# Four cross-attention layers on one core: first-layer masks as matrix products, values of two heads per product, stacks loaded by halves of the heads

## The chip, the cores and the metric

The kernel runs on one core of a Trainium2 chip. The time is that of the device for one launch, in microseconds. TensorE runs at one of two clock levels, 1.2 and 2.4 GHz; the profile gives the granted clock as a share of the higher one.

## What is computed

Eight sequences of 256 tokens with 256 features each go through four cross-attention layers, one after the other. Each layer has its own weights; the context (64 tokens of 256 features per sequence) is the same for all. In words:

```
layer 0: q = x Wq, k = ctx Wk, v = ctx Wv   (32 query heads of 8, 8 key heads; additive mask 256 x 64)
         a = softmax(q k^T / sqrt(8) + mask) v ;  x = layernorm(x + a Wo)
layer 1, 2: keys and values from [x ; ctx] (16 heads of 16, 320 keys; integer key mask)
         a = softmax(q k^T / 16 + mask) v ;  x = x + a Wo, rmsnorm, MLP 256-1024-256 with gelu, residual
layer 3: layernorm(x) gives q, ctx gives k and v (16 heads of 16, 64 keys; boolean key mask)
         a = softmax(...) v ; x = x + a Wo, layernorm, MLP, residual
```

Everything is float32. In this input the additive mask is all zeros and no bias differs from zero.

## The kernel before

**Stages.** One sequence of one layer is a unit, 32 in all. Its work has four stages: A (load the tokens, transpose, q, k and v, split q and k into three bf16 terms, write these to DRAM, load them back as a stack), S (scores by token, their maximum per token and head, the negated maxima put back into the stack), O (transposed scores, exponential, values), M (transposes back, division, output projection, norm, MLP). `AHEAD = {"A": 2, "S": 1, "O": 0, "M": -1}`: in a period, A of sequence k+2, S of k+1, O of k and M of k-1 run side by side. So a sequence passes through four periods.

**Order.** `TIMES` gives each step a place in a period of 65 units; `whole_order` sorts all steps of all sequences by it, and every engine and the queue of SyncE carries out its own in this order. Every wait is on a semaphore and holds up all that stands behind it on its engine.

**The stack.** Two SBUF tiles, `stacks`, one for even and one for odd sequences. Six terms of the queries and of the keys lie below each other in the partitions, row 96 holds the key mask (zeros in the first layer) and rows 97 and 98 the negated maximum in two bf16 parts against ones in the keys, so that one bf16 product gives score, mask and maximum. `load` (SP, L1439 to L1473) waits until the values of the sequence before the last are done, then issues, in the first layer, three mask DMAs, and in all layers one for the mask row, three for the queries and six for the keys. `scores` (L701 ff.) waits for all of them before its first product. ScalarE's `fill` (L885) writes zeros and ones into the whole stacks at the start.

**First layer's mask.** VectorE adds it to each score tile of eight heads (L1125) before the maximum (L1132), and to each transposed tile of four heads (L1159) before the exponential (L982). There are eight tiles of either kind per sequence.

**Values.** `values` (L773) multiplies the exponentials of one head by a weight tile of 32 columns (values, ones for the sum, padding), four heads side by side in a group; the first layer has eight groups per sequence, the others four. VectorE copies each group out (L1168), TensorE transposes it (L783), VectorE divides (L1176, L1181).

**Numbers.** Projections and MLP use three fp32r products each (high x high, high x low, low x high; L611 to L613); VectorE makes the high part and GpSimd the low one.

## Time and profile before

| what | value |
|---|---|
| three runs | median 1405.76 us (1398.72 to 1407.74) |
| profiled execution | 1391.68 us, span 1389.9 us |
| mean granted clock | 0.855 |
| TensorE products busy | 1121.7 us, 81% |
| VectorE busy | 929.3 us, 67% |
| ScalarE, GpSimd busy | 552.3 us (40%), 452.2 us (33%) |

Busy times are those of one execution; a product's end is modelled and products overlap, so TensorE at 95% is full. The span has stages with different limits, so shares of the whole say little here. In the timeline the distance from one start to the next tells what an instruction costs its engine; its own length can be longer.

### The profile page before, as it was taken

Reading aid. Unit: us, or ns where it says so; the run is one execution under the profiler, and the core shown is the slowest. Engines: PE = TensorE matmul, PEld = TensorE weight load, DVE = VectorE, ACT = ScalarE, POOL = GpSimd, SP = SyncE. Lnnn points to the kernel's source line nnn. Section 1 sums busy time; section 2 is a strip of 40 time slices with the busy share of each in tenths; the row PEclk is TensorE's granted clock in tenths of the full one; section 3 lists DMA queues with packets and bytes.
Section 4 is the critical chain, followed back from the end, with each engine's and each line's share of the span. In section 5 each row is a group of like instructions: output and inputs, shape, how many; then the busy total and the mean of one; then the engine's idle time right before and its main releaser. Section 6 shows DMA issues by size and latency. Waiting matters only on the chain. (4 is left out here: it accounts for less than half of the span.)

```text
span 1389.9 us, 26249 instructions
## 1 busy us (share of the span) xinstructions
PE 1121.7 (81%) x9520; PEld 838.6 (60%) x9520; DVE 929.3 (67%) x2609; ACT 552.3 (40%) x1090; POOL 452.2 (33%) x443
## 2 busy tenths in 40 slices
PE   1366676776778999999999899999887778989775
PEld 1234444454446777776777677777666666767554
DVE  2468978877767766777667776677866665565432
ACT  5112222221235455565354655546553233333221
POOL 2001111131116343344343634434333453333332
PEclk9756766676788999999899999999998777787877
DMA  2434433324543455433455345553223533222000
GB/s 58 64 59 76 80 53 66 67 63 89 110 79 115 85 100 103 88 78 86 81 111 94 109 80 95 103 103 72 64 61 76 128 76 68 61 64 60 21 16 16
DMA packets 100456, 107.02 MB, mean 77 GB/s; under 512 B 21208, under 2 KB 89960, under 8 KB 96104
## 3 DMA queue, kind: packets, MB, share of 16 engines
q1 hardware_dynamic: 100328, 105.35, 37.1%
q8 instruction: 77, 1.26, 0.4%
q14 instruction: 51, 0.42, 0.1%
HBM read 74.82 MB, written 29.83 MB: 75 GB/s over the span
## 5 line engine op out<-in xcount | busy, mean ns | idle before, releaser
L1132 DVE TENSOR_REDUCE peak<-bank 128x1 f32<-128x320 f32 (+1 forms) x544 | 263.7, 496 | 122.0 <-PE bank L715 120.3
L715 PE MATMUL bank<-stacks 97*128 97x64 bf16 (+1 forms) x1280 | 202.9, 260 | 96.9 <-DMA stacks<-k_terms 60.6
L715 PEld LDWEIGHTS bank<-stacks 97*128 97x128 bf16 x1280 | 83.3, 108 | 177.8 <-DMA stacks<-k_terms 66.8
L982 ACT ACTIVATE p_lat<-bank 128x512 f32<-128x512 f32 x256 | 147.7, 597 | 96.6 <-PE bank L749 95.1
L1352 POOL TENSOR_TENSOR h_t_lo<-h_full,h_t_hi 128x512 fp32r<-128x512 f32 x96 | 124.6, 1299 | 93.9 <-DVE h_t_hi L1230 93.9
L773 PE MATMUL bank<-p_ctx,va_ctx 128*32 128x256 f32 x1280 | 120.2, 453 | 10.7 <-DVE o_t L1168 10.5
L930 ACT ACTIVATE va_ctx<-bank 64x128 f32<-64x128 f32 x64 | 17.4, 272 | 275.5 <-PE bank L613 274.7
L1282 POOL TENSOR_TENSOR c_t_lo<-c_raw,c_t_hi 128x256 fp32r<-128x256 f32 x32 | 23.4, 731 | 317.8 <-DVE c_t_hi L999 317.8
L611 PE MATMUL bank<-w_hi,h_t_hi 128*128 128x256 f32 x384 | 118.1, 308 | 5.2 <-POOL h_t_lo L1352 4.7
L611 PE MATMUL bank<-y_t_hi,w_hi 128*128 128x256 f32 x384 | 116.7, 304 | 4.2 <-POOL y_t_lo L1346 4.2
L749 PE MATMUL bank<-stacks 99*128 99x256 bf16 x512 | 102.6, 286 | 7.6 <-ACT p_lat L982 4.2
L612 PE MATMUL bank<-y_t_lo,w_hi 128*128 128x256 f32 x384 | 108.7, 283 | 0.0
L613 PE MATMUL bank<-y_t_hi,w_lo 128*128 128x256 f32 x384 | 108.4, 282 | 0.0
L612 PE MATMUL bank<-w_lo,h_t_hi 128*128 128x256 f32 x384 | 107.9, 281 | 0.0
L613 PE MATMUL bank<-w_hi,h_t_lo 128*128 128x256 f32 x384 | 107.8, 281 | 0.0
L955 ACT ACTIVATE h_full<-bank,col 128x256 f32<-128x256 f32 x192 | 80.0, 472 | 59.7 <-PE bank L613 40.7
L1168 DVE COPY o_t<-bank 128x256 f32<-128x256 f32 x160 | 66.9, 418 | 37.8 <-PE bank L773 37.5
L611 PEld LDWEIGHTS bank<-y_t_hi,w_hi 128*128 128x128 f32 x384 | 74.5, 194 | 11.0 <-issue 9.6
L1230 DVE CAST h_t_hi<-h_full 128x512 fp32r<-128x512 f32 x96 | 59.8, 624 | 30.6 <-ACT h_full L955 29.9
L611 PEld LDWEIGHTS bank<-w_hi,h_t_hi 128*128 128x128 f32 x384 | 72.7, 189 | 11.0 <-issue 7.8
L743 PE MATMUL bank<-stacks 99*64 99x256 bf16 x640 | 76.9, 338 | 2.9 <-DMA stacks<-peak_t 2.9
L1346 POOL TENSOR_TENSOR y_t_lo<-o_full,y_t_hi 128x512 fp32r<-128x512 f32 x24 | 30.6, 1274 | 141.6 <-DVE y_t_hi L1225 141.6
(132 smaller groups left out, 2908.1 us busy)
## 6 DMA issues: line engine op xcount, KB each, us to landing
stacks<-k_terms SPq DMA_DIRECT2D x96, 160.0 KB
q_terms<-q_term SPq DMA_DIRECT2D x192, 64.0 KB
stacks<-q_terms SPq DMA_DIRECT2D x32, 384.0 KB
w_raw<-in_w SPq DMA_DIRECT2D x38, 256.0 KB, 4.1
stacks<-q_terms SPq DMA_DIRECT2D x32, 256.0 KB
k_terms<-k_term SPq DMA_DIRECT2D x96, 80.0 KB
x_in<-y_out SPq DMA_DIRECT2D x24, 256.0 KB, 5.4
xc<-x_in SPq DMA_DIRECT2D x24, 256.0 KB, 8.1
```

The costliest lines, as they stand in the source:

```text
L611: pe.matmul(dst, a[0], b[0], start=first, stop=False)
L612: pe.matmul(dst, a[0], b[1], start=False, stop=False)
L613: return pe.matmul(dst, a[1], b[0], start=False, stop=last)
L715: last = pe.matmul(tile(S0, use)[:, i * cfg.keys:(i + 1) * cfg.keys], stack_q(s)[0:KS, h0 + i, t * P:(t + 1) * P], stack_k(s)[0:KS, (h0 + ...
L743: last = pe.matmul(tile(T0, n)[half:half + SC, i // 2 * S:(i // 2 + 1) * S], stack_k(s)[0:KST, h * cfg.kvheads // cfg.heads, cfg.c0:cfg.c0 ...
L749: last = pe.matmul(tile(T0, n)[:, t * S:(t + 1) * S], stack_k(s)[0:KST, h, t * P:(t + 1) * P], stack_q(s)[0:KST, h, :], start=True, stop=True)
L773: last = pe.matmul(tile(O0, g)[VW * i:VW * (i + 1), 0:S], a, b, start=(t == 0), stop=(t == parts - 1), tile_position=(0, VW * i))
L955: act.activation(h_full[:, n % 2, i, :], tile(M0, cfg.m_h + n)[:, i * S:(i + 1) * S], ACT.Gelu_apprx_tanh, bias=column(cfg, "b1", 2 * n + ...
L982: act.activation(dst.rearrange("p a s -> p (a s)"), src, ACT.Exp).then_inc(exp_done, 1)
L1132: dve.tensor_reduce(peak[:, t, h0:h0 + cfg.spu], src, AX.X, ALU.max).then_inc(peak_done, 1)
L1168: dve.tensor_copy(o_t[:, g, :], tile(O0, g)[:, 0:S]).then_inc(o_t_ready, 1)
L1352: pool.tensor_tensor(h_t[1][:, 2 * n:2 * n + 2, :], h_full[:, n % 2, :, :], h_t[0][:, 2 * n:2 * n + 2, :].bitcast(F32), ALU.subtract)\
```

## The change

**Masks.** In the first layer TensorE writes the mask into the PSUM tile: two products of 512 columns, the identity (fp32r) times the mask's high and low part, and the score products add to it. The passes L1125 and L1159 go; the maximum and the exponential read PSUM. The mask is loaded ahead into one tile; GpSimd limits it to -1e30 from below and splits it (three passes of 384 columns). Mask row and zero rows leave the first layer's stack: 48 rows and two for the maximum.

**Values.** In the first layer a value product takes two heads: the weight tile has 32 columns for two heads of 16 (8 values, 8 ones), the moving tile the exponentials of both. So there are four groups of eight heads instead of eight of four, with half of the copies, transposes, reciprocals and divisions, each division twice as wide.

**Halves.** The load of every layer is two steps, each with DMAs for half of the heads, waiting for the transposed scores of the same half of the sequence before the last; the scores wait for their own half.

**Other.** `fill` writes only rows 96 and up, in the first layer's time, for the second; a small VectorE fill serves the first. VectorE's division waits for the norm before it. The table `TIMES` is new in all its values.

```diff
@@ Cfg
+        self.in_rows = mask != "add"
+        self.terms = len(K_TERMS) * self.dh
+        self.ks = MASK_ROW + 1 if self.in_rows else self.terms
+        self.kst = self.ks + 2
+        self.vw = 2 * self.dh
+        self.gh = P // self.vw
+        self.groups = heads // self.gh
...
-        self.st_group = 5 if latent else 1
+        self.st_group = 5 if latent else self.gh // 4
...
@@ TIMES (some of its lines)
-    "A load":          ( 28.366,  18.609,  29.652),
+    "A load":          ( 32.062,  25.974,  32.387),
+    "A load+":         (  6.364,   7.869,   5.854),
...
-    "S score":         ( -0.342,  -0.321,   3.332),
-    "S score+":        (  3.862,   0.962,   7.349),
+    "S score":         (  2.565,   0.301,   4.538),
+    "S score+":        (  3.847,   0.972,   6.775),
...
+    "A mask":          ( 10.672, -37.590,   9.517),
+    "A mask.hi":       ( 47.420,  17.462,  42.732),
+    "A mask.lo":       ( 61.447,   2.478, -18.647),
...
@@ weight_steps
-            put(0.0, "fill", 0)
-            put(29.5, "fill", 1)
...
+                put(70.0 + 30 * n, "fill", n)
...
@@ scores
-                if n == 0:
-                    pe.wait_ge(stack_loaded[s.par], after(stack_loaded[s.par], s, ALL))
+                if n % (cfg.s_uses // 2) == 0:
+                    loaded = stack_loaded[n // (cfg.s_uses // 2)][s.par]
+                    pe.wait_ge(loaded, after(loaded, s, ALL))
                 use = cfg.score_use(n)
                 wait_free(pe, s, S0, use)
                 t, h0 = score_at(cfg, n)
+                if cfg.mask == "add":
+                    pe.wait_ge(mask_l, after(mask_l, s, ALL))
+                    for part in (mask_hi, mask_lo):
+                        m = part[s.par][:, t * SC:(t + 1) * SC].unsqueeze(1).to_broadcast([P, cfg.spu, SC])
+                        pe.matmul(tile(S0, use)[:, :].rearrange("p (h k) -> p h k", k=SC), ident_r[:, :], m,
+                                  start=part is mask_hi, stop=False)
...
@@ scores_t
+                if cfg.mask == "add":
+                    for part in (mask_hi, mask_lo):
+                        m = part[s.par][:, QT * SC:QT * SC + S].unsqueeze(1).to_broadcast([P, 2, S])
+                        pe.matmul(tile(T0, n)[:, :].rearrange("p (a s) -> p a s", a=2), ident_r[:, :], m,
+                                  start=part is mask_hi, stop=False)
...
@@ values
+                        if cfg.gh == 8:
+                            a, b = va_pair[s.par][:, h, :], exponents(cfg, h // 2)[:, h % 2, :]
...
@@ fill
-                for first, last, cols, which in ((0, MASK_ROW, used // 2, 0), (MASK_ROW, P, STACK // 2, 1)):
...
+                words = stacks[n][MASK_ROW:P, :].bitcast(F32)
...
@@ maximum
-                    dve.tensor_tensor(s_tmp[:, n % 2, :, :], scored, m, ALU.add).then_inc(s_masked, 1)
...
@@ divide
+                if n == 0 and b.cfg:
+                    if b.cfg.mlp:
+                        wait_full(dve, b, M0, b.cfg.m_nt)
+                    else:
+                        dve.wait_ge(g_ready, after(g_ready, b, ALL))
...
@@ GpSimd, new
+            def masks_hi(s, _):
+
+                pool.wait_ge(masks_loaded, after(masks_loaded, s, ALL))
+                wait_full(pool, s.before(2), T0, -1)
+                pool.tensor_scalar(mask_raw, mask_raw, NEG, None, ALU.max).then_inc(mask_h, 1)
+                pool.wait_ge(mask_h, after(mask_h, s, 1))
+                pool.tensor_copy(mask_hi[s.par], mask_raw).then_inc(mask_h, 1)
+
+            def masks_lo(s, _):
+                pool.wait_ge(mask_h, after(mask_h, s, ALL))
+                pool.tensor_tensor(mask_lo[s.par], mask_raw, mask_hi[s.par].bitcast(F32), ALU.subtract)\
+                    .then_inc(mask_l, 1)
...
@@ SyncE
-                wait_full(sp, s.before(2), O0, -1)
...
+            def load(s, half):
+
+                cfg, dh, b = s.cfg, s.cfg.dh, s.before(2)
+                loaded = stack_loaded[half][s.par]
+                heads = slice(half * cfg.half, (half + 1) * cfg.half)
+                kvheads = slice(half * cfg.kvheads // 2, (half + 1) * cfg.kvheads // 2)
+                if b.cfg is cfg:
+                    wait_full(sp, b, T0, cfg.st_uses // 2 * (half + 1) - 1)
+                else:
+                    wait_full(sp, b, T0, -1)
...
+                    sp.dma_start(stack_q(s)[dh * first:dh * (first + n), heads, :].rearrange("p h s -> p (h s)"),
+                                 terms[0:n * dh, heads, :].rearrange("p h s -> p (h s)")).then_inc(loaded, 16)
...
```

## Rows read from the trace of the kernel before

**Rows 1.** View by windows, cut at first maxima, last row one period: length, busy (instructions) per engine, clock, DMA

```profile
0.00:44.00 44.00, 7.64 (x48) 6.80 (x49) 7.74 (x27) 19.74 (x14) 9.08 (x19) 1.00 0.32 58
44.00:284.60 240.60, 155.59 (x1428) 99.94 (x1425) 188.88 (x505) 50.74 (x115) 31.58 (x43) 0.68 0.39 70
284.60:467.90 183.30, 144.46 (x1084) 97.71 (x1084) 133.75 (x360) 58.41 (x118) 54.08 (x47) 0.77 0.45 92
467.90:1021.60 553.70, 521.75 (x4699) 402.19 (x4697) 393.98 (x1111) 297.12 (x587) 218.89 (x197) 0.98 0.45 91
1021.60:1289.80 268.20, 224.15 (x1786) 177.47 (x1788) 169.56 (x502) 101.78 (x212) 108.51 (x109) 0.82 0.30 71
1289.80:1389.90 100.10, 68.06 (x484) 54.48 (x482) 35.36 (x109) 24.52 (x46) 30.08 (x28) 0.77 0.05 14
136.60:168.60 32.00, 21.72 (x226) 14.13 (x226) 29.34 (x83) 8.02 (x18) 5.21 (x7) 0.77 0.39 73
```

**Rows 2.** Timeline of VectorE in the first layer: start, length, instruction

```profile
152.23 0.68 DVE L1159 TENSOR_TENSOR p_lat<-bank,p_lat 128x512 f32<-128x512 f32 x1
152.82 0.68 DVE L1125 TENSOR_TENSOR p_lat<-bank,p_lat 128x512 f32<-128x512 f32 x1
153.54 0.69 DVE L1132 TENSOR_REDUCE peak<-p_lat 128x8 f32<-128x512 f32 x1
```

**Rows 3.** Groups with shapes apart, fourth layer, VectorE: maximum straight from PSUM

```profile
L1132 DVE TENSOR_REDUCE peak<-bank 128x8 f32<-128x512 f32 x20 | 13.7, 685 | 1.5 <-PE bank L715 1.5
```

**Rows 4.** Timeline of TensorE's products in the same period

```profile
150.22 0.41 PE L743 MATMUL bank<-stacks 99*64 99x256 bf16 x4
150.56 0.41 PE L715 MATMUL bank<-stacks 97*128 97x64 bf16 x8
150.90 0.64 PE L773 MATMUL bank<-p_ctx,va_ctx 128*32 128x256 f32 x8
151.47 0.39 PE L611 MATMUL bank<-x_t_hi,w_hi 128*128 128x256 f32 x1
151.69 0.28 PE L612 MATMUL bank<-x_t_lo,w_hi 128*128 128x256 f32 x1
151.81 0.28 PE L613 MATMUL bank<-x_t_hi,w_lo 128*128 128x256 f32 x1
```

**Rows 5.** Timeline of the DMA issues of the first layer (SyncE's queue)

```profile
130.08 1.20 SPq L1467 DMA_DIRECT2D stacks<-q_terms  x3
...
154.59 3.83 SPq L1427 DMA_DIRECT2D q_terms<-q_term  x6
...
162.07 1.20 SPq L1467 DMA_DIRECT2D stacks<-q_terms  x3
```

**Rows 6.** TensorE's first score product of a sequence, first layer

```profile
141.37 0.41 PE L715 MATMUL bank<-stacks 97*128 97x64 bf16 x8 [1.25 <-DMA stacks<-k_terms]
```

**Rows 7.** Timeline of the start

```profile
6.99 7.89 ACT L885 ACTIVATE stacks<-fill_words 96x4352 f32<-96x4352 f32 x2
...
15.33 0.72 PEld L642 LDWEIGHTS bank<-ident,xc 128*128 128x128 f32 x4 [5.28 <-issue]
...
30.37 1.20 SPq L1467 DMA_DIRECT2D stacks<-q_terms  x3
...
42.62 0.45 PEld L715 LDWEIGHTS bank<-stacks 97*128 97x128 bf16 x8 [18.20 <-DMA stacks<-k_terms]
```

**Rows 8.** Who waited for whom, periods of the first layer: microseconds in total, times, longest

```profile
PE bank L715 <- DMA stacks<-k_terms: 24.7, 7, 8.9
```

**Rows 9.** The same view for the second and third layer

```profile
PE bank L715 <- DMA stacks<-k_terms: 7.8, 9, 1.9
```

**Rows 10.** Groups with shapes apart: a GpSimd pass and a VectorE pass, first layer

```profile
L1303 POOL TENSOR_TENSOR x_t_lo<-x_full,x_t_hi 128x512 fp32r<-128x512 f32 x7 | 8.9, 1277 | 49.6 <-DVE x_t_hi L1088 49.6
...
L1105 DVE TENSOR_TENSOR q_term<-q_rest,q_term 128x512 bf16<-128x512 f32 x7 | 4.8, 685 | 0.0
```

**Rows 11.** The same VectorE pass in the second and third layer

```profile
L1105 DVE TENSOR_TENSOR q_term<-q_rest,q_term 128x512 bf16<-128x512 f32 x14 | 20.4, 1460 | 0.0
```

More of the change, by code:

```diff
@@ new lines @@
+    "A mask.lo":       ( 61.447,   2.478, -18.647),
+    "O exp":           ( -1.230,   2.052,  -5.257),
+    "O values":        (  5.817,   8.537,   0.685),
+    "O out":           (  7.454,  10.597,   2.953),
+    "M again":         (-39.811,   3.053, -53.378),
+    "M residual":      (  6.216,   3.780,  -7.098),
+    "M divide.turn":   (-28.416, -24.513,  -2.408),
+    "M divide.turn+":  (  0.505,   0.245,   0.162),
+    "M divide":        (-24.958,  -6.376,   0.006),
+    "M back":          (  0.926,   1.679,   0.459),
@@ new lines @@
+    "M back.act":      (  2.626,   1.674,   0.288),
+    "M back.hi":       (  5.414,   3.275,   3.586),
+    "M back.lo":       (  4.975,   3.669,   3.198),
+    "M proj":          (  8.855,   5.648,   6.215),
+    "M proj.out":      ( 12.544,   9.361,   7.369),
+    "M residual2":     ( -8.351,   8.401,   7.455),
+    "M norm":          ( 22.048,   9.382,   7.488),
+    "M norm+":         (  0.916,   0.277,   0.244),
+    "M norm.turn":     (-20.326,  14.722,  12.947),
+    "M norm.act":      ( 39.544,  13.414,  16.022),
@@ L211 @@
+    "M store":         ( 68.629,  69.037,  74.053),
+    "M gamma":         ( 37.714,   2.200,  12.586),
+    "M beta":          ( 55.912,  67.318, 106.727),
 }
@@ L299, in weight_steps @@
         put(33.99, "rows", 0)
+        if cfg.n == 0:
+            for n in range(2):
+                put(70.0 + 30 * n, "fill", n)
+                put(10.0 + 20 * n, "fill.values", (1, n))
+                put(80.0 + 20 * n, "fill.sums", (1, n))
     elif k == 1 and cfg.mlp:
@@ new lines, in masks @@
+            def masks(s, _):
+                sp.wait_ge(mask_l, after(mask_l, s))
+                sp.dma_start(mask_raw[:, 0:QT * SC].rearrange("p (t k) -> p t k", t=QT),
+                             of(mask_q, s).rearrange("(t p) k -> p t k", p=P)).then_inc(masks_loaded, 16)
+                for half in range(2):
+                    sp.dma_start(mask_raw[half * SC:(half + 1) * SC, QT * SC:MASK], of(mask_k, s))\
+                        .then_inc(masks_loaded, 16)
+            def load(s, half):
[7 more added lines that the diff above has]
+                    wait_full(sp, b, T0, -1)
+                if cfg.n == 0 and s.k < 2:
+                    sp.wait_ge(keys_filled, s.k + 1)
+                if cfg.n == 1 and s.k < 2:
+                    sp.wait_ge(filled, s.k + 1)
+                if cfg.n == 1 and s.first:
+                    sp.wait_ge(mask_written, 16)
+                if cfg.in_rows:
+                    which, at = {"int": (0, S - cfg.c0), "bool": (1, S)}[cfg.mask]
+                    src = mask_dram[which][s.index():s.index() + 1, at:at + cfg.keys]
+                    sp.dma_start(stack_k(s)[MASK_ROW:MASK_ROW + 1, kvheads, :],
+                                 src.unsqueeze(1).to_broadcast([1, cfg.kvheads // 2, cfg.keys])).then_inc(loaded, 16)
@@ L1491, in _ @@
             does["A", "tokens"] = tokens
+            does["A", "mask"] = masks
             does["M", "again"] = tokens_again
```

343 lines of the change are left out of this document (142 added, 201 removed).

## Prediction

> **What bounds the kernel now.** I read the windows first, cut at the start of the first maximum of a sequence so that each is a whole number of periods (one sequence enters, one leaves) [rows 1]. The reader is to see four regimes. The seven periods of the first layer take 240.6 us, 34.4 each; VectorE is busy 188.9 (27.0 per period), TensorE 155.6 at a mean clock of 0.68, so neither fills the span. In the second and third layer (553.7 us, 13 periods of 42.6) TensorE is busy 94% at a clock of 0.98: that stage is TensorE's. The fourth layer (268.2 us, 7 periods of 38.3) has it 84% busy at 0.82. Between them lie four mixed periods of 45.8 us, where the first layer drains while the second fills, and ahead 44 us in which TensorE does 7.6.
>
> The view by waits says what holds the first layer in spite of a half idle TensorE: its first score product waits for the stack's DMA once in each of seven periods, 24.7 us in all [rows 8]; in the second and third layer the same wait sums to 7.8 us [rows 9]. The timeline shows a loop behind it: the first score product starts at 141.37 [rows 6]; the next sequence's query product stands behind it in TensorE's order and starts at 151.47 (10.1 us) [rows 4]; the stores of its terms start at 154.59 (3.1), the stack's load at 162.07 (7.5) [rows 5]. The earlier load went out at 130.08 and its first product ran at 141.37 (11.3) [rows 5, 6]. 10.1 + 3.1 + 7.5 + 11.3 = 32.0 us, the length of that period [rows 1]. In the same period VectorE is busy 29.3 of 32.0, so it binds together with the loop. A faster VectorE alone would leave the loop, and a shorter loop alone would leave VectorE; the change touches both.
>
> **VectorE, first layer.** Gone are eight mask sums ahead of the maxima and eight ahead of the exponentials. One takes 0.72 us from its start to the next instruction's, the other 0.59 [rows 2]: 8 x 0.72 + 8 x 0.59 = 10.5 us per sequence. The maximum now reads PSUM: 0.685 us there in the fourth layer at the same size, 0.69 from SBUF here, so nothing [rows 2, 3]. Two heads per value product make four eviction copies of eight; each is half as wide as a pass of 0.68 [rows 2], I count 0.4: 1.6 us. Reciprocals and divisions are half as many and twice as wide: between 0 and 1 us, I take 0.4. VectorE falls from 27.0 to 14.5 us per period and stops to bind.
>
> **TensorE, first layer.** Added are 32 products of 512 columns in fp32r, two for each of 16 tiles. The nearest rows are fp32r products of 256 columns with starts 0.12 us apart at the high clock [rows 4]; 512 columns cost 0.24 if columns count, 0.12 if only the issue did: 32 x 0.24 = 7.7 us (bounds 3.8 and, at the low clock, 15.4). The value products of eight heads cost two groups of 0.57 [rows 4]; four of eight groups go, -2.3 us. Eight transposes of 128 columns go, at most the 0.14 of a value product each, -1.1. The score and transposed-score groups (0.34 each, [rows 4]) stay; fewer rows in them are no fewer columns. TensorE's present work is between 16.7 us (21.72 busy times 0.77) and 21.7 [rows 1]; I take 18. After: 18 + 7.7 - 2.3 - 1.1 = 22.3 us at the high clock, 26 at a mean clock of 0.85.
>
> **The loop, first layer.** From first score to query product: 10.1 us, plus mask products of about 1.7 (seven), less VectorE's masks in between: 11. To the stores: 3.1. Stores to load: between them stood three mask DMAs and the mask row; the mask DMAs now go out ahead of the stores and the row is gone, so 7.5 becomes about 5. Load to product: 11.3, of which the issue is some 3; the first score now needs half of the bytes, 3.2 + 8.1 / 2 = 7.3, and 0.5 for its own mask products. 11 + 3.1 + 5 + 7.3 + 0.5 = 27 us. The second half lands some 5 us later and is asked for only after four score tiles. Who comes last next: the loop at 27, TensorE at 22 to 26, VectorE at 15. With two limits this close I add 1: **a period of 28 us**, bounds 25 (TensorE at the high clock with its in-order waits) and 33 (the load gains nothing and TensorE stays at 0.68: 22.3 / 0.68). (34.4 - 28) x 7 = 45 us saved, bounds 66 and 10.
>
> A rule of the Trainium skill speaks against halving: its page DMA: Bandwidth & Descriptors (section Bandwidth) asks for transfers of a MiB and calls those under 64 KB bound by descriptors. By it a half would take more than half of the time; the sum with no gain of the load would be 4 us longer per period, which is the second rival below. No row of before has a half load, and the key loads were far below that size already.
>
> GpSimd gets three passes of 384 columns per sequence. One of 512 takes 1.277 us [rows 10], so about 1 us each, in an engine busy 31.6 of 240.6 us [rows 1]: nothing on the path. The cost can be on VectorE: the last query term takes 685 ns in the first layer and 1460 in the next two, where GpSimd is busier [rows 10, 11]; three such collisions are 2.3 us on a VectorE with 13 us free, so nothing. The Trainium skill (SBUF — State Buffer, section on SBUF's two sides) has the rule: GpSimd and VectorE share a pair of ports under an exclusive lock. By it the 2.3 us would be certain rather than possible; the sum stays. New waits: TensorE's scores wait for the split mask, whose passes are placed a sixteenth of a period earlier; behind it the whole of TensorE is queued, and I take nothing, up to 1 us per period. VectorE's division now waits for the previous norm's transposes or products; it is in order behind them already.
>
> **The start.** ScalarE's filling of the stacks runs 7.89 us from 6.99 and holds back the transposes until 15.33 [rows 7]; its second part and the zero rows are not needed either. The transposes then start 4.7 us earlier. The load at 30.37 comes 4.7 + 2.3 earlier, and half of it suffices where first score came 12.2 us later at 42.62 [rows 7]: 4 us. Together 11 us, bounds 5 and 14.
>
> **The mixed periods.** Four periods of 45.8 us, VectorE 33.4 and TensorE 36 busy in each at 0.77 [rows 1]. First-layer masks lie in about three of them, and the loop's load is halved in all; I take 4 us each, 17 us, bounds 5 and 35.
>
> **Layers two to four.** Their arithmetic is unchanged. The halved load can give back at most the 7.8 us of [rows 9] in the TensorE-bound stretch; the fourth layer's period has no such wait of weight. The whole order table is new, though, and moves steps of every layer; I find no reason for a sign. Zero, bounds -25 and +25 us over 922 us.
>
> **Sum.** -45 - 11 - 17 + 0 = -73 us against the profiled execution's own 1391.7 us (span 1389.9): 1318.7. The median of the runs is 1405.8, 1.0% above it; scaled likewise, **1332 us**.
>
> **Rivals.** (1) The looser loop also speeds the later layers. For it: the fourth layer has no full engine. Against: two layers of three have TensorE at 94%. It would give 25 us more: 1306. (2) The load doesn't get faster by halves: each half still needs 11.3 us, the first-layer period is 32, and the saving 17 + 11 + 10 = 38 us: 1367. For it: nothing shows that half of the bytes land in half of the time. (3) The order table costs later: in layers two and three the load is placed at 26.0 instead of 18.6 of 65, 4.8 us later in a period of 42.6, its second half 5 us after that; if 2 us of it come to stand on TensorE's path in each of 24 periods, 48 us are lost: about 1382. Against: TensorE now waits 0.6 us per period there. (4) The other side: TensorE becomes the bound at the low clock. It is at 0.68 now [rows 1], with 65% busy. The period is 22.3 us over the clock, so below 0.65 it is longer than today's 34.4; at 0.60 it is 37.2, +20 us, mixed periods +10, start -11: 1425. Against: where TensorE is busy 94% the clock is 0.98, and where 84%, 0.82. (5) The values of two heads or the masks take more than their row (say the 512 columns cost the low clock's 0.48 always): 15.4 instead of 7.7, period 31 to 33, again near 1367.
>
> **Chances.** Forecast 0.62; rival (1) 0.12; (2) and (5) together 0.13; (3) 0.08; (4) 0.05. What a measurement of this kernel can tell from no change is about 1%, 14 us: under 1391.7 is faster. The forecast, (1), (2), (5) and part of (3) are: 0.92; same 0.04; slower 0.04. The range leaves out (3), (4) and a part of (1): 1298 to 1374.
>
> **What would show it.** First-layer periods of 28 us (25 to 33) between first maxima; VectorE busy near 15 per period there; TensorE's mask products 0.24 us apart at the high clock; the first score's wait for the stack small; first score product near 31 us instead of 42.6; the clock in the first layer above 0.8; the later layers' periods at 42 and 38. I am wrong if the first-layer period stays above 32, if its clock stays at 0.68, or if the later layers' periods move by over 1 us.

## The result and the profile after

The changed kernel takes 1319.32 us (median of 4 runs, 1307.15 to 1332.32), the kernel before 1404.72 (4 runs, 1398.72 to 1407.74) in the same set. Its time is 0.9369 of the one before, 95% interval 0.9324 to 0.9413: 6.3% faster. A second set gave 1314.19 against 1399.47, ratio 0.9362 (0.931 to 0.9415); its label is `again`. The profile of the first set is of its slowest run (1332.32 us, span 1330.5), which the ratio leaves out (the two medians as they stand give 0.939), so most rows below are from `again` (span 1316.6 us); both are the same kernel.

View by windows of the changed kernel, cut as [rows 1]: start, seven periods of the first layer, four mixed, thirteen of the second and third layer, seven of the fourth, tail. Columns as there.

```profile
0.00:36.80 36.80, 8.25 (x45) 6.56 (x45) 7.32 (x26) 4.53 (x11) 10.55 (x22) 0.81 0.35 70
36.80:238.80 202.00, 181.58 (x1409) 107.59 (x1410) 113.40 (x334) 59.28 (x119) 54.03 (x69) 0.87 0.39 86
238.80:398.10 159.30, 140.10 (x1039) 95.19 (x1038) 108.26 (x310) 54.83 (x113) 52.31 (x45) 0.84 0.39 102
398.10:947.80 549.70, 523.98 (x4703) 404.93 (x4703) 394.12 (x1112) 298.64 (x592) 220.62 (x201) 0.97 0.36 92
947.80:1218.30 270.50, 217.16 (x1806) 174.19 (x1808) 174.83 (x501) 101.93 (x213) 103.76 (x106) 0.85 0.26 70
1218.30:1316.60 98.30, 63.67 (x464) 54.04 (x457) 36.41 (x108) 21.83 (x43) 30.00 (x28) 0.84 0.05 14
```

The same view of the first profile of the changed kernel, its first-layer row alone:

```profile
37.00:254.80 217.80, 202.17 (x1415) 119.56 (x1415) 113.24 (x335) 59.57 (x119) 53.78 (x69) 0.79 0.36 79
```

Set against [rows 1], the first layer went from 240.6 to 202.0 us (28.9 per period), the mixed periods from 183.3 to 159.3, the start from 44.0 to 36.8; the rest moved by 4.0 down, 2.3 up and 1.8 down. That is 73 us. VectorE's busy time in the first layer fell from 188.9 to 113.4, TensorE's rose from 155.6 to 181.6 at a clock of 0.87 instead of 0.68. TensorE is now busy 90% of that stage, and the two profiles of the one kernel differ by 15.8 us in it with the granted clock, 0.87 and 0.79.

Single periods show it more sharply. Two of the first profile, then one of `again`, all with the same work (217 or 218 instructions of TensorE):

```profile
97.90:132.20 34.30, 33.05 (x217) 19.68 (x217) 17.95 (x60) 15.26 (x20) 7.83 (x10) 0.70 0.30 69
196.90:224.20 27.30, 26.06 (x218) 15.77 (x218) 17.57 (x56) 7.84 (x18) 7.84 (x10) 0.94 0.44 97
124.00:151.10 27.10, 24.71 (x217) 14.66 (x218) 17.69 (x56) 7.85 (x18) 7.87 (x10) 1.00 0.37 80
```

At a clock of 0.70 TensorE is busy 96% of a period of 34.3 us, as long as a mean period of before (34.4); at 0.94 and 1.00 the period is 27. So with a high clock the changed kernel has its gain in the first layer, and with a low one it loses it for that period.

Waits in the first layer (`again`), beside [rows 8]:

```profile
DVE peak L1150 <- PE bank L741: 58.0, 32, 9.8
...
PE bank L738 <- POOL h_t_lo L1318: 3.1, 1, 3.1
...
PE bank L738 <- DMA stacks<-k_terms: 2.0, 3, 1.4
```

The 24.7 us for the stack have become 2.0, and in the second and third layer, where [rows 9] had 7.8, the wait has no row any more. VectorE is now the one that waits.

Timeline of TensorE in one first-layer period (`again`), beside [rows 4] and [rows 6]; L738 and L769 are the mask products, L741 and L775 the score groups, L808 values, L630 to L632 projections:

```profile
121.84 0.22 PE L632 MATMUL bank<-c_t_hi,w_lo 128*64 128x64 f32 x1
121.90 0.48 PE L769 MATMUL bank<-h_t_hi,ident_r 128*128 128x512 f32 x1
122.22 0.39 PE L769 MATMUL bank<-h_t_lo,ident_r 128*128 128x512 f32 x1
122.53 0.41 PE L775 MATMUL bank<-stacks 50*64 50x256 bf16 x4
122.87 0.51 PE L738 MATMUL bank<-h_t_hi,ident_r 128*128 128x512 f32 x1
123.21 0.40 PE L738 MATMUL bank<-h_t_lo,ident_r 128*128 128x512 f32 x1
123.54 0.40 PE L741 MATMUL bank<-stacks 48*128 48x64 bf16 x8
...
129.26 0.28 PE L632 MATMUL bank<-w_hi,o_f_lo 128*128 128x256 f32 x1
129.37 0.40 PE L769 MATMUL bank<-h_t_hi,ident_r 128*128 128x512 f32 x1
129.61 0.40 PE L769 MATMUL bank<-h_t_lo,ident_r 128*128 128x512 f32 x1
129.94 0.41 PE L775 MATMUL bank<-stacks 50*64 50x256 bf16 x4
...
131.27 0.38 PE L630 MATMUL bank<-x_t_hi,w_hi 128*128 128x256 f32 x1
```

From one start to the next a mask product between bf16 groups takes 0.33 or 0.34 (122.87, 123.21, 123.54). The one that follows an fp32r projection of 256 columns takes 0.24 (129.37 to 129.61), the one after it 0.33 again, before a bf16 group. But the one at 121.90, which follows an fp32r projection of 64 columns on a weight tile of 64, takes 0.32 as well. The 256-column projections stay 0.12 apart. The score groups keep their 0.33 to 0.34 with 48 and 50 rows where they had 97 and 99 [rows 4].

Timeline of the DMA issues in the same period, beside [rows 5]:

```profile
113.90 1.08 SPq L1503 DMA_DIRECT2D stacks<-q_terms  x3
...
117.09 1.03 SPq L1503 DMA_DIRECT2D stacks<-q_terms  x3
...
134.37 5.23 SPq L1458 DMA_DIRECT2D q_terms<-q_term  x6
...
141.79 1.08 SPq L1503 DMA_DIRECT2D stacks<-q_terms  x3
```

The loop is read as before: load 113.90, first mask product 122.87 (9.0 us), score 123.54 (0.7), query product 131.27 (7.7), stores 134.37 (3.1), load 141.79 (7.4). The sum is 27.9, against 32.0 in the period of before. The mask product at 122.87 waited for nothing: TensorE was at work until then, so the half may have landed earlier. A sum from one load to the next closes in any case; that the loop binds is shown by the waits and by `whole_load` and `wait_both`, not by the sum.

Groups of the first layer with shapes apart, VectorE and GpSimd, beside [rows 3] and [rows 10]:

```profile
L1150 DVE TENSOR_REDUCE peak<-bank 128x8 f32<-128x512 f32 x56 | 38.4, 685 | 58.1 <-PE bank L741 58.0
L1131 DVE TENSOR_TENSOR q_term<-q_rest,q_term 128x512 bf16<-128x512 f32 x7 | 5.5, 788 | 0.2
```
```profile
L1312 POOL TENSOR_SCALAR xn<-xn 128x384 f32<-128x384 f32 x7 | 8.2, 1167 | 27.3 <-PE bank L775 23.5 <-DMA xn<-in_mask_k 3.5
L1318 POOL TENSOR_TENSOR h_t_lo<-xn,h_t_hi 128x384 fp32r<-128x384 f32 x7 | 7.1, 1010 | 0.6
```

The maximum straight from PSUM takes 685 ns. GpSimd's three passes take 1167, 1010 and 523 ns; TensorE waited for the last of them once in the stage, 3.1 us. The last query term rose from 685 to 788 ns; in the second and third layer it is 1448, near the 1460 of [rows 11].

The start, beside [rows 7] (timeline of `again`): the first transposes, the first load, the first mask product of TensorE.

```profile
12.18 1.09 PE L661 MATMUL bank<-ident,xc 128*128 128x128 f32 x4 [1.86 <-ACT k_full L928]
...
26.11 1.08 SPq L1503 DMA_DIRECT2D stacks<-q_terms  x3
...
35.03 0.80 PE L738 MATMUL bank<-h_t_hi,ident_r 128*128 128x512 f32 x1 [6.32 <-DMA stacks<-k_terms]
```

The transposes come 3.2 us earlier than the 15.33 of before, the load 4.3 us earlier, and its first half is used 8.9 us after the issue, where the whole one took 12.2. The run `whole_load` below has 12.2 at this place too (26.13 to 38.31), with all else as in the changed kernel.

### The profile page after: what moved, and what is told of

It reads as the page before. It is cut to its first block and busy times, and to the rows that moved or that the text cites. A ratio compares the mean times of both kernels' runs of the same rounds, so it can differ in the third digit from the quotient of the medians.

```text
span 1330.5 us, 26242 instructions
## 1 busy us (share of the span) xinstructions
PE 1154.8 (87%) x9456; PEld 853.1 (64%) x9456; DVE 833.4 (63%) x2388; ACT 540.6 (41%) x1088; POOL 470.4 (35%) x470
## 5 line engine op out<-in xcount | busy, mean ns | idle before, releaser
L1150 DVE TENSOR_REDUCE peak<-bank 128x1 f32<-128x320 f32 (+1 forms) x608 | 308.1, 517 | 204.0 <-PE bank L741 198.6
L741 PE MATMUL bank<-stacks 48*128 48x64 bf16 (+2 forms) x1280 | 197.4, 251 | 12.8 <-DVE peak L1150 11.4
L1004 ACT ACTIVATE p_lat<-bank 128x512 f32<-128x512 f32 x288 | 164.5, 595 | 104.1 <-PE bank L782 75.3
L741 PEld LDWEIGHTS bank<-stacks 97*128 97x128 bf16 (+1 forms) x1280 | 78.5, 103 | 88.4 <-issue 44.5
L630 PE MATMUL bank<-y_t_hi,w_hi 128*128 128x256 f32 x384 | 120.6, 314 | 10.4 <-POOL y_t_lo L1376 6.4
L630 PE MATMUL bank<-w_hi,h_t_hi 128*128 128x256 f32 x384 | 120.2, 313 | 4.8 <-POOL h_t_lo L1382 4.8
L631 PE MATMUL bank<-y_t_lo,w_hi 128*128 128x256 f32 x384 | 112.3, 292 | 0.0
L632 PE MATMUL bank<-y_t_hi,w_lo 128*128 128x256 f32 x384 | 111.8, 291 | 0.0
L632 PE MATMUL bank<-w_hi,h_t_lo 128*128 128x256 f32 x384 | 108.0, 281 | 0.0
L1004 ACT ACTIVATE p_ctx<-bank 128x512 f32<-128x512 f32 x128 | 75.6, 597 | 76.5 <-PE bank L775 75.9
L630 PEld LDWEIGHTS bank<-y_t_hi,w_hi 128*128 128x128 f32 x384 | 78.0, 203 | 14.3 <-issue 7.8
L963 ACT ACTIVATE va_ctx<-bank 64x128 f32<-64x128 f32 x48 | 13.0, 271 | 180.8 <-PE bank L632 180.2
L630 PEld LDWEIGHTS bank<-w_hi,h_t_hi 128*128 128x128 f32 x384 | 73.0, 190 | 10.7 <-issue 7.1
L631 PEld LDWEIGHTS bank<-y_t_lo,w_hi 128*128 128x128 f32 x384 | 77.9, 203 | 0.0
L632 PEld LDWEIGHTS bank<-y_t_hi,w_lo 128*128 128x128 f32 x384 | 77.1, 201 | 0.0
```

What stands on the lines that cost most here:

```text
L630: pe.matmul(dst, a[0], b[0], start=first, stop=False)
L631: pe.matmul(dst, a[0], b[1], start=False, stop=False)
L632: return pe.matmul(dst, a[1], b[0], start=False, stop=last)
L741: last = pe.matmul(tile(S0, use)[:, i * cfg.keys:(i + 1) * cfg.keys], stack_q(s)[0:cfg.ks, h0 + i, t * P:(t + 1) * P], stack_k(s)[0:cfg.ks ...
L1004: act.activation(exponents(cfg, n).rearrange("p a s -> p (a s)"), tile(T0, n)[:, :], ACT.Exp)\
L1150: dve.tensor_reduce(peak[:, t, h0:h0 + cfg.spu], src, AX.X, ALU.max).then_inc(peak_done, 1)
```

## The experiments

Theory A is the prediction's: the first layer is bound by VectorE and by a loop through the stack's load together, and each part of the change shortens one of them. The rivals are that one of the parts is idle baggage, that the gain comes from an earlier release rather than from earlier arrival, and that the order table does the work. A fourth is the granted clock, which differs from run to run and from stage to stage. Ratios are to the kernel before in the same set, with 95% intervals; its medians there were 1399.47, 1394.34 and 1400.61 us.

**The same kernel again: `again`.** No edit.

> The changed kernel once more, as the base of the runs beside it. Both theories: 0.93 to 0.945 of the kernel before. In a profile that is not the slowest of its runs I expect first-layer periods nearer 28 us than 31.1, because TensorE's clock there is higher than 0.79; if they stay at 31 at a higher clock, TensorE's clock is not what separates the runs.

Measured: 1314.19 us, 0.9362 (0.931 to 0.9415). The result stands.

**Mask products of 256 columns: `split_256`.** Each of the 32 products becomes two.

```diff
-                        m = part[s.par][:, t * SC:(t + 1) * SC].unsqueeze(1).to_broadcast([P, cfg.spu, SC])
-                        pe.matmul(tile(S0, use)[:, :].rearrange("p (h k) -> p h k", k=SC), ident_r[:, :], m,
-                                  start=part is mask_hi, stop=False)
+                        m = part[s.par][:, t * SC:(t + 1) * SC].unsqueeze(1).to_broadcast([P, cfg.spu // 2, SC])
+                        for c in range(2):
+                            pe.matmul(tile(S0, use)[:, c * S:(c + 1) * S].rearrange("p (h k) -> p h k", k=SC),
+                                      ident_r[:, :], m, start=part is mask_hi and c == 0, stop=False)
...
```

> Each mask product of 512 columns is made in two of 256. In the trace of the change a mask product of 512 columns costs 0.335 us at the high clock, where two projection products of 256 cost 0.24. Theory A, the long form is what costs: two of 256 take 0.24, 0.095 us less for each of 32, 3.0 us per sequence and 20 to 25 us in all, as TensorE is 93% busy in the first layer: ratio about 0.92. Theory B, the columns or the operand cost it (identity weights, a moving tile read several times): the pairs still take 0.335 or more, and the time stays at that of the unsplit kernel or is up to 10 us longer.

Measured: 1322.61 us, 0.9398 (0.9343 to 0.9454), no difference that the intervals show. Timeline of TensorE:

```profile
217.37 0.51 PE L739 MATMUL bank<-h_t_hi,ident_r 128*128 128x256 f32 x2
217.71 0.40 PE L739 MATMUL bank<-h_t_lo,ident_r 128*128 128x256 f32 x2
```

Two products of 256 columns take the same 0.34 us as one of 512. So neither the width of 512 nor a cost per instruction makes the mask products dearer than the 0.24 that columns alone would give.

**Loads whole again: `whole_load`.** Every stack is loaded in one step and waited for once; the table is kept.

```diff
-                if n % (cfg.s_uses // 2) == 0:
-                    loaded = stack_loaded[n // (cfg.s_uses // 2)][s.par]
+                if n == 0:
+                    loaded = stack_loaded[0][s.par]
...
+                if half:
+                    return
+                heads, kvheads = slice(0, cfg.heads), slice(0, cfg.kvheads)
+                wait_full(sp, b, T0, -1)
...
```

> The halved load undone in all layers: one load of all heads at the place of the first half, the first score waits for all. My theory from the prediction, the stack's loop is a limit: first-layer periods 3 to 4 us longer, TensorE again waiting for the stack's DMA, and 25 to 45 us more in all. Rival, TensorE's own work has taken over as the bound (93% busy in the first layer): under 10 us more, as the load hides behind it.

Measured: 1380.01 us, 0.9846 (0.9794 to 0.9897), 66 us longer than the changed kernel in the same set, more than either theory gave. Windows (first layer, fourth layer) and waits (first layer):

```profile
40.10:283.10 243.00, 207.78 (x1410) 122.68 (x1410) 113.01 (x335) 59.49 (x119) 53.88 (x69) 0.77 0.39 71
...
1018.90:1283.00 264.10, 212.93 (x1807) 170.92 (x1808) 175.24 (x502) 101.84 (x213) 103.44 (x106) 0.87 0.31 72
```
```profile
DVE peak L1150 <- PE bank L741: 93.5, 32, 13.1
...
PE bank L738 <- DMA stacks<-k_terms: 22.7, 7, 5.3
```

The first layer is as long as before the change (243.0 against 240.6 us) with VectorE busy only 113 us of it: the wait for the stack is back (22.7 us, against 24.7 of before), and VectorE, freed, waits. The lighter VectorE gives nothing while the loop is as long as it was; here it comes with the mask products on TensorE, and no run has the one without the other. Of the 41.0 us that the stage is longer than in `again`, 14.8 are idle time of TensorE (35.2 against 20.4); in the other 26.2 it is busy with the same products, at 0.77 instead of 0.87. So 15 us of the loss are idle time, and the rest goes with the granted clock. That the idle time lowered the clock is likely but not shown: the first profile of the changed kernel had 0.79 with less idle time (15.6). The fourth layer, however, is 6.4 us shorter without the halves.

**VectorE's passes back: `vector_back`.** The mask products stay, and VectorE copies each tile before the maximum and before the exponential, 16 passes per sequence where the masks had been added.

```diff
+                if cfg.n == 0:
+                    scored = tile(S0, use)[:, :].rearrange("p (h k) -> p h k", k=SC)
+                    dve.tensor_scalar(s_tmp[:, n % 2, :, :], scored, 0.0, None, ALU.add).then_inc(s_masked, 1)
...
+                dve.tensor_scalar(st_tmp[:, g % 2, :, :], tile(T0, g)[:, :].rearrange("p (a s) -> p a s", a=2),
+                                  0.0, None, ALU.add).then_inc(st_masked, 1)
...
```

> VectorE gets its two passes per tile back, as plain copies of each score tile ahead of the maximum and of each transposed tile ahead of the exponential (sixteen per sequence of the first layer), beside the mask products. Theory, relief of VectorE was a condition of the gain: VectorE goes from 16 to 26.5 us per period, the period to 34 or more, and 20 to 40 us are lost. Rival, the loop and the clock set the period both before and after: under 10 us more.

Measured: 1387.3 us, 0.9896 (0.9848 to 0.9944), 73 us longer than the changed kernel. Windows, first layer:

```profile
38.00:302.90 264.90, 231.27 (x1409) 134.23 (x1408) 183.32 (x442) 61.92 (x119) 55.52 (x70) 0.67 0.29 65
```

Nor does the shorter loop give anything with VectorE as loaded as before: 37.8 us per period, at a clock of 0.67. The passes add 70 us to VectorE's busy time and 63 us to the stage, though VectorE is busy only 69% of it: each maximum and each exponential now stands behind a copy of its own tile. Of the 63 us TensorE idles 13.2 more, and for 49.7 it is busy with the same products at the lower clock (231.3 against 181.6 us). So this run shows that the passes had to go; whether their cost lies in VectorE's total or in the way from TensorE to the maximum and the exponential, it can't part.

**First score waits for both halves: `wait_both`.** The loads go out in halves and are released in halves; only the use waits for the whole.

```diff
-                if n % (cfg.s_uses // 2) == 0:
-                    loaded = stack_loaded[n // (cfg.s_uses // 2)][s.par]
-                    pe.wait_ge(loaded, after(loaded, s, ALL))
+                if n == 0:
+                    for half in range(2):
+                        loaded = stack_loaded[half][s.par]
+                        pe.wait_ge(loaded, after(loaded, s, ALL))
```

> The loads stay in two steps with their own waits, but the first score of a sequence waits for both halves. If it is the arrival of half of the bytes that shortens the loop, nearly all of the 66 us of the whole load come back here: 45 to 65 us over the changed kernel. If it is the earlier release (each half waits only for its own half of the sequence before the last), under 15 us.

**Release late: `late_release`.** Each half waits for all transposed scores of the sequence before the last; the use is by halves.

```diff
-                if b.cfg is cfg:
-                    wait_full(sp, b, T0, cfg.st_uses // 2 * (half + 1) - 1)
-                else:
-                    wait_full(sp, b, T0, -1)
+                wait_full(sp, b, T0, -1)
```

> The loads stay in two halves and the scores wait for their own half, but each load waits for all transposed scores of the sequence before the last. Arrival theory: no change, within 5 us of the changed kernel, since the loads stand behind the query stores in the queue anyway. Release theory: 40 to 60 us more.

Measured, in one set: `wait_both` 1359.23 us, 0.9739 (0.9683 to 0.9794); `late_release` 1310.9 us, 0.9401 (0.9338 to 0.9464). Windows, first layer, of the one and of the other:

```profile
38.90:268.80 229.90, 201.41 (x1410) 118.39 (x1410) 113.19 (x334) 59.42 (x119) 53.91 (x69) 0.78 0.35 75
```
```profile
36.90:234.60 197.70, 179.88 (x1414) 106.83 (x1414) 113.19 (x335) 59.16 (x119) 53.90 (x69) 0.90 0.40 88
```

Waiting for the second half costs 48 us against `late_release`; releasing late makes no difference that the intervals show. What the halves give is the earlier first use, not the earlier issue: the loop through the load is real. Of the first layer's 32.2 us between the two, TensorE idles 10.7 more and is busy 21.5 more, at 0.78 instead of 0.90. Of the 66 us of `whole_load` the 48 are the larger part; what makes the rest was not tried.

**Mask products in bf16: `masks_bf16`.** Identity and both mask parts are bf16, so that no product in the score stage is fp32r; the mask keeps about 16 bits of its fraction.

```diff
-        mask_hi, mask_lo = ([h_t[i][:, :, :].rearrange("p c s -> p (c s)")[:, p * MASK:(p + 1) * MASK] for p in range(2)]
-                            for i in range(2))
+        mask_t = sb("mask_t", [P, 4, MASK], BF16)
+        mask_hi, mask_lo = ([mask_t[:, 2 * i + p, :] for p in range(2)] for i in range(2))
...
-                        pe.matmul(tile(S0, use)[:, :].rearrange("p (h k) -> p h k", k=SC), ident_r[:, :], m,
+                        pe.matmul(tile(S0, use)[:, :].rearrange("p (h k) -> p h k", k=SC), ident16[:, :], m,
...
```

> The mask's high and low part and the identity are bf16 instead of fp32r (so only some 16 bits of the mask are kept). Theory: a mask product of 512 columns costs 0.335 us not for its columns (0.21 to 0.24) but because a change between bf16 and fp32r products costs about 0.1 us each way (a projection product right before a mask product brings it down to 0.24); here mask and scores are all bf16, a mask product takes 0.21 to 0.24, 3 us per sequence, 15 to 25 us in all. Rival: the columns or the read of the moving tile cost it, and it stays at 0.335 and the time too.

**No mask products: `no_masks`.** The first layer's additive mask is left out altogether; GpSimd still prepares it.

```diff
-                    for part in (mask_hi, mask_lo):
-                        m = part[s.par][:, t * SC:(t + 1) * SC].unsqueeze(1).to_broadcast([P, cfg.spu, SC])
-                        pe.matmul(tile(S0, use)[:, :].rearrange("p (h k) -> p h k", k=SC), ident_r[:, :], m,
-                                  start=part is mask_hi, stop=False)
...
-                if cfg.mask == "add":
-                    for part in (mask_hi, mask_lo):
...
```

> The mask products are left out and nothing takes their place; the waits for the split mask stay. It leaves the additive mask out of the first layer. If TensorE is the bound of the first layer now, 32 products of 0.335 us are 10.7 us per sequence: first-layer periods of 20 to 22 us and 50 to 65 us less than the changed kernel. If the stack's loop is the bound, periods of 26 to 27 and 10 to 25 us less.

Measured: `masks_bf16` 1308.77 us, 0.9376 (0.933 to 0.9423); `no_masks` 1301.8 us, 0.9318 (0.9261 to 0.9374), 7 us less in the same set, and 6 less by the ratios than the changed kernel, with intervals that overlap. Timeline of TensorE in `masks_bf16`:

```profile
182.15 0.60 PE L769 MATMUL bank<-mask_t,ident 128*128 128x512 bf16 x2
182.68 0.41 PE L775 MATMUL bank<-stacks 50*64 50x256 bf16 x4
```

Windows, first layer, of `no_masks`:

```profile
35.40:230.60 195.20, 147.15 (x1200) 100.81 (x1197) 115.06 (x334) 58.41 (x119) 55.06 (x69) 0.57 0.42 89
```

In bf16 a pair takes 0.53 us (182.15 to 182.68) where the fp32r pair takes 0.67, with the same shapes and the same neighbours. So the type has a part in the extra 0.1 us. That it is the change of type between neighbours fits the row at 129.37 but not the one at 121.90, and isn't shown. A product still takes 0.27, not the 0.21 to 0.24 expected, and of the 15 to 25 us expected the ratios show none (the first layer is 192.5 us against 202.0 in the profiles). Without the products TensorE is busy 75% instead of 90%, its clock is 0.57 instead of 0.87, and the first layer is 6.8 us shorter; most periods are 26.3 to 27.1. So the products, 10.7 us of TensorE per sequence, cost about 1 us per period, and nothing in the middle of the stage: three periods of `again` at a clock of 1.00 (96.3 to 177.6) take 27.1 on average. Two readings fit and this run can't part them: the loop holds the period near 27 either way, and the lower clock gives back what the missing work saved. What the products are to TensorE comes out alike from both rows: 181.58 x 0.87 - 147.15 x 0.57 = 74 us for the window's 215 recorded mask products, 0.34 each, an estimate that agrees with the 0.335 of the timeline (32 of them make 10.7 us per sequence).

**Steps behind the load: `queue_order`.** I thought the context load and three other steps ahead of the first half's load held it up, and put them behind it in the first layer's column.

```diff
-    "A ctx":           (-36.177, -59.054, -53.546),
-    "A ctx.hi":        (-25.880,   1.224,  -5.890),
+    "A ctx":           (-23.500, -59.054, -53.546),
+    "A ctx.hi":        (-15.000,   1.224,  -5.890),
...
-    "S neg.load":      ( 23.720,  57.022,  17.397),
+    "S neg.load":      (33.000,  57.022,  17.397),
...
-    "M again":         (-39.811,   3.053, -53.378),
+    "M again":         (-24.000,   3.053, -53.378),
```

> Only the first layer's column of the order table is changed: the maxima's load, the second load of the tokens and the context's load go behind the first half of the stack's load in SyncE's queue instead of ahead of it. In the changed kernel the loop of the first layer is 10.4 us from first maximum to query stores, 6.5 to the load, 9.7 to the next first maximum. If this loop is the bound, 1.5 to 2 us go from its middle term and first-layer periods come to 25 us: 10 to 15 us less in all. If TensorE is (22 us of products at the high clock, more at the lower), under 5 us.

**The same, and the fourth layer's load whole: `queue_whole_last`.**

```diff
-                if n % (cfg.s_uses // 2) == 0:
+                if n == 0 or cfg.n < 3 and n % (cfg.s_uses // 2) == 0:
...
+                if cfg.n == 3:
+                    if half:
+                        return
+                    heads, kvheads = slice(0, cfg.heads), slice(0, cfg.kvheads)
+                    wait_full(sp, b, T0, -1)
...
```

> The same, and in the fourth layer the load in one piece again. With the whole load everywhere the fourth layer's seven periods took 264.0 us against 270.5; if that is the halving's price there (ten more DMAs to issue per sequence), this is 5 to 7 us faster than the kernel beside it; if it was chance or came from the layers before, within 3 us.

Measured: 1374.06 us, 0.9815 (0.9776 to 0.9854), and 1369.35, 0.9791 (0.975 to 0.9831). Waits of the first layer in `queue_order` (40.4 to 291.6):

```profile
DVE c_t_hi L1022 <- DMA c_raw<-in_ctx_t: 27.6, 6, 6.1
...
PE bank L630 <- POOL c_t_lo L1297: 11.4, 6, 3.6
...
PE bank L769 <- DMA stacks<-peak_t: 8.6, 5, 3.3
```

The idea was wrong by sign: 50 us are lost by the spans (1366.4 against 1316.6), 62 by the ratios. The context, small as its load is, now goes out behind the stack's load; VectorE waits for it 27.6 us in six periods, and a projection stands behind it in TensorE's order (11.4 us of waiting). The maxima's load, moved too, costs TensorE another 8.6. Before the first maximum VectorE waits 13.3 us for the context: its load is issued at 32.35 instead of 24.61, and is used 4.5 us after the issue instead of 2.1, so most of that wait is the later issue. The first layer takes 251.2 us, 49.2 more than in `again`; TensorE idles 10.8 of them and is busy for 38.4, at a clock of 0.71. The order of the small loads ahead of the big one is worth keeping; what each of the four steps costs was not tried. Fourth layer of `queue_whole_last`, by windows:

```profile
1003.40:1267.80 264.40, 211.40 (x1806) 170.02 (x1808) 175.23 (x502) 101.79 (x213) 103.53 (x106) 0.87 0.31 72
```

264.4 us against 270.2 in `queue_order` and 264.1 in `whole_load`: in the fourth layer the halves cost some 6 us; whether by the transfers' size, the more issues or the waits, no run parts. In whole runs the difference (4.7 us) is within the intervals.

**The old filling at the start: `old_fill`.** ScalarE fills all rows of the stacks in the first layer's time again, and the transposes stand behind it.

```diff
+            put(0.0, "fill", 0)
+            put(29.5, "fill", 1)
+            put(0.1, "fill.keys", 0)
+            put(29.6, "fill.keys", 1)
...
-                put(70.0 + 30 * n, "fill", n)
...
```

> ScalarE's filling of both stacks goes back to the start, with its old size and place, and the small VectorE fill waits for it. If the 7 us shorter start came from its removal, the first maximum goes from 37 back to 42 to 44 and the total rises by 5 to 10 us. If the start is short because half of a stack is enough, under 2 us.

Measured: 1314.89 us, 0.9412 (0.9372 to 0.9452), some 6 us more by the ratios, intervals overlapping. Windows, start:

```profile
0.00:41.80 41.80, 8.72 (x45) 7.14 (x45) 7.48 (x27) 20.27 (x15) 10.71 (x22) 1.00 0.27 61
```

The start is 5.0 us longer, as expected.

**The old order from the second layer on: `old_order_later`.** The second and third column of the table are those of before, with the second half's load straight behind the first; the first layer's column stays.

```diff
-    "A tokens":        (  3.365,   1.365,   2.964),
-    "A ctx":           (-36.177, -59.054, -53.546),
+    "A tokens": (3.365, 1.963, 1.676),
+    "A ctx": (-36.177, -42.677, 3.214),
...
```

> The order table's columns for the second, third and fourth layer are those of the kernel before (where a step exists in both; the second half's load directly behind the first). If the new order matters there, the seven periods of the fourth layer or the thirteen of the second and third move by over 10 us. My theory: within 8 us in all, since the two profiles have 553.7 against 549.7 us and 268.2 against 270.5 us there.

Measured: 1351.67 us, 0.967 (0.963 to 0.971), 37 us more than `old_fill` in the same set, 42 more by the ratios than the changed kernel. My theory fell. Windows, mixed and fourth-layer periods, then waits of the fourth layer:

```profile
235.30:410.50 175.20, 146.96 (x1038) 98.37 (x1038) 107.83 (x310) 55.17 (x113) 51.66 (x45) 0.79 0.38 97
...
959.50:1248.50 289.00, 227.61 (x1790) 180.31 (x1788) 169.23 (x501) 101.88 (x213) 107.14 (x108) 0.78 0.24 67
```
```profile
PE bank L630 <- POOL o_f_lo L1359: 21.5, 6, 9.5
DVE st_A L1065 <- DMA xc<-x_in: 20.0, 6, 4.7
```

The same two waits in the fourth layer of `again`:

```profile
PE bank L630 <- POOL o_f_lo L1359: 10.9, 6, 5.8
DVE st_A L1065 <- DMA xc<-x_in: 3.1, 3, 2.7
```

The second and third layer don't care (549.0 us); the mixed periods are 15.9 us and the fourth layer 18.5 us longer. What the norm waits for is the tokens' load, 20.0 us instead of 3.1, and the output projection waits twice as long for its terms. With whole loads the old order needed 268.2 us for the fourth layer [rows 1], so it is the pair, halves in the old order, that loses. Which of the steps of the column does it was not tried.

## Why the prediction was right, and where its terms were off

Predicted 1332.0 (1298 to 1374), measured 1319.3. The sum of the terms was -73 us against the profiled execution, and the profile of `again` is 73.3 us shorter. That close an agreement is luck: the terms missed by +6.4 us (first layer), +3.8 (start), -7.0 (mixed periods) and -3.5 (later layers), which cancel. The medians, too, fell by 85 us in either set, 6.3% instead of the 5.2% forecast: the profiled execution of before (1391.68) was faster than all four timed runs of the set. The mechanism of the first layer held in the main. Of the signs named, the mask products came 0.33 us apart and not 0.24, the first score product at 36.2 us and not 31, and the clock was above 0.8 in `again` but 0.79 in the first profile.

**First layer, period 28 (25 to 33).** 28.9 in `again`, 31.1 in the first profile, 28.2 in `late_release` (197.7 / 7), so -38.6 us in `again` where -45 was predicted. The argument of two limits at once is supported from both sides: with either of them put back the first layer takes 243.0 or 264.9 us, no less than before. The sum says little of what the granted clock takes. With either limit back it is 0.77 and 0.67, and TensorE's longer busy time with the same products makes more of the loss (26.2 of 41.0 us, 49.7 of 62.9) than its waiting. Both runs keep the table that was made for the whole change; one made for each might lose less, and that was not tried. Nor was the pairing of heads in the value products undone by itself.

**VectorE, 14.5 per period.** 16.2 (113.4 / 7). The eight maxima are at 685 ns as taken; the last query term gained 0.1 us, where three collisions with GpSimd would have been 2.3. I took a full period's 10.5 us of masks from a mean that counts the thinner first periods: the window of [rows 1] holds 50 of the transposed passes, not 56, some 0.5 us per period. Where the other 1.1 us lie is not traced; they are without effect, since VectorE waits 58 us of the stage.

**TensorE, 22.3 per period at the high clock.** In three periods of `again` the clock was 1.00, and TensorE was busy 24.6 to 24.7 us. The mask product was the mis-sized term: 0.335 us where it stands between bf16 groups, not 0.24, which is 10.7 us per sequence instead of 7.7. TensorE's work of before was somewhat too high in turn: five full periods (109.9 to 284.6) give 16.4 to 17.1 by busy time times clock, an estimate, where I took 18. With both put right the sum is about 24.

**The loop, 27.** 27.9 in the period shown. Its parts: load to first score 9.6 (predicted 7.8; TensorE was at work until then, so the load itself may have been quicker), score to query product 7.7 (11), to the stores 3.1 (3.1), to the load 7.4 (5). TensorE's order around these steps is a new one, and what the table alone gave to either term no run parts. At the start, where TensorE did wait for it, the half is used 8.9 us after its issue and the whole was after 12.2 [rows 7]: a quarter less time, not 3.3 and half of 8.1.

**The rule on transfer sizes.** `whole_load` and `wait_both` decide it by the path: the halves save 66 us, though a half does not land in half of the time (8.9 us from issue to use against 12.2). The Trainium skill (DMA: Bandwidth & Descriptors, section Bandwidth) asks for large transfers. The fourth layer, where no wait of TensorE for the stack shows in either profile, agrees with it: it is 6 us shorter with the whole load (264.1 and 264.4 us against 270.5).

**The start, -11 (bounds -5 and -14).** -7.2. Undone one at a time, the fill is worth 5.0 (`old_fill`) and the half 3.3 (40.1 in `whole_load` against 36.8); I had 7 and 4.

**The mixed periods, -17.** -24.0. `whole_load` has 180.8 us there, `vector_back` 164.7, so putting back the whole load costs 21.5 us and putting back the passes 5.4. I had counted the masks in three of the periods and sized the load's part too low.

**Later layers, 0.** -4.0, +2.3 and -1.8 us, so the number held. The reason didn't: I found no reason for a sign in the order, and the order is worth some 40 us to a kernel with halves. It is what keeps the later layers from paying for the halves; the zero is a cost avoided, not an edit without effect.

**The rivals.** (1) No: the second to fourth layer gained 1.7 us together. (2) No: the halves arrive earlier, and `wait_both` shows what it would be without: 1359 us, near the 1367 given. (3) Its mechanism, the load placed later, didn't cost: the wait of [rows 9] is gone. (4) No in the time, but the first layer is now close to it: busy 90% and 93% in the two profiles, and its length goes with the granted clock (0.90 in `late_release`: 197.7; 0.87: 202.0; 0.82 in `old_fill`: 210.9; 0.79: 217.8 us). Two periods of the first profile came near the rival: 34.3 us at 0.70, where 22.3 over the clock would give 31.9. The runs of the changed kernel, 1307 to 1332 us, go with their clocks too (0.908 and 0.888). (5) Its premise is half true (0.335, not the 0.48 of the low clock), its price is not: `no_masks` recovers some 6 us of the 74 that the products occupy.

## What to carry to other kernels

When a stage is bound by a busy engine and by a loop of loads at the same time, relieve both in one change: with one of the two undone 1 to 1.5% was left here, with both 6.3%. Compare the granted clock of such runs as well as their waits: here most of the time lost was TensorE's same work at a lower clock. Look for the loop by following one sequence round (first use, producer, store, load, first use) and adding its parts; split a load where its first use is on that loop, and leave it whole where nobody waits. After splitting, look at the order of the small loads and of the steps around it again: keeping the old one for the later layers cost 37 us here.

## What the runs showed of the hardware

- An fp32r product of 512 columns at the high clock takes 0.24 us between a 256-column fp32r projection and another fp32r product (129.37), 0.33 to 0.34 beside a bf16 group, and 0.32 after an fp32r projection of 64 columns (121.90); in bf16 it takes 0.27 beside bf16 groups. Each change of type costing about 0.1 us fits most of these rows, not the 0.32; no run changed the type alone.
- Score groups of eight bf16 products of 64 columns, and of four of 256, take 0.33 to 0.34 us with 48 or 50 rows as with 97 or 99.
- One kernel was granted a clock of 0.79 and 0.87 in the same stage in two executions, and 0.90 in a third with only the release edited, with TensorE busy 90% or more in each. With TensorE busy 75%, in `no_masks`, it was 0.57: with less work on TensorE came a lower clock, and the stage was only 6.8 us shorter.
- A small load issued behind the stack's loads was used 4.5 us after its issue at the start of `queue_order`, and 2.1 us after it in `again`, where it goes out ahead of them. This and three other steps moved with it made 50 to 60 us in a reordering that removed or added no work.
